# Adjacency tiles built from 16-bit one-hot rows and a weight in three 16-bit pieces, with the building in other steps

## What was changed

The one-hot rows are 16-bit (BF16) and stored with the 8 pairs of a batch innermost, against a counter tile `steps` repeated 8 times. The float32 weight is split at the start into three 16-bit pieces that add up to it, and the key row is multiplied by each; `make` then runs three 16-bit matmuls a pair that accumulate in PSUM, in place of one in float32. The batches are made after groups 0 to 2 and the tile is applied after groups 3 to 7; the last group comes after the application, and VectorE prepares the batches by the table HOT_AT. The factor `good`, which was multiplied into the pairs' weights, is applied when the output is copied.

```diff
--- before
+++ after
@@ -43,8 +43,9 @@
 assert FAST * GC <= NCH and SLOTS == 4 and G % SLOTS == 0 and NT % (G - 1) == 0
 AHEAD = 4
 assert BATCHES == G and BATCHES % AHEAD == 0 and PAIRS + AHEAD * PB <= RUNS * P
-BUILD_AT = {1: (0, 1, 2), 2: (3, 4, 5), 3: (6, 7)}
-APPLY_AT = {4: (0, 13), 5: (13, 25), 6: (25, 37), 7: (37, 49)}
+BUILD_AT = {0: (0, 1), 1: (2, 3, 4), 2: (5, 6, 7)}
+APPLY_AT = {3: (0, 10), 4: (10, 20), 5: (20, 30), 6: (30, 40), 7: (40, 49)}
+HOT_AT = {0: (4, 5), 1: (6, 7), 4: (8,), 5: (9,), 6: (10,), 7: (11,)}
 
 HEADS, DH = 8, 64
 INNER = HEADS * DH
@@ -301,19 +303,27 @@
             step(nc.vector.scalar_tensor_tensor(slot_key, slot_key, float(NT), high, ALU.mult, ALU.add))
             step(nc.vector.scalar_tensor_tensor(slot_low, high, -float(P), run_src, ALU.mult, ALU.add))
             mark.slots = step.n
+            for k in range(RUNS):
+                n = min(P, PAIRS + AHEAD * PB - k * P)
+                full, left = fields_psum[:, k % 2, 2 * P:2 * P + n], rest[:, k % 2, 0:n]
+                high_ew, mid_ew, low_ew = (m.pair_ew[:, piece, k * P:k * P + n] for piece in range(3))
+                dve.wait_ge(high_out, k + 1)
+                nc.vector.tensor_tensor(left, full, high_ew, ALU.subtract).then_inc(rest_out, 1)
+                dve.wait_ge(rest_out, 2 * k + 1)
+                nc.vector.tensor_copy(mid_ew, left).then_inc(rest_out, 1)
+                dve.wait_ge(rest_out, 2 * k + 2)
+                nc.vector.tensor_tensor(low_ew, left, mid_ew, ALU.subtract).then_inc(fields_out, 1)
 
             dve.wait_ge(bad_summed, 1)
             step(nc.vector.tensor_reduce(bad[:, :], bad_psum[:, 0:8], AX, ALU.add))
             step(nc.vector.tensor_scalar(m.bad[:, :], bad[:, :], 1.0, None, ALU.min))
-            step(nc.vector.tensor_scalar(good[:, :], m.bad[:, :], -1.0, 1.0, ALU.mult, ALU.add))
+            step(nc.vector.tensor_scalar(m.good[:, :], m.bad[:, :], -1.0, 1.0, ALU.mult, ALU.add))
             step(nc.vector.tensor_scalar(count_f[:, :], m.bad[0:1, :], float(NG - 1), 1.0, ALU.mult, ALU.add))
             step(nc.vector.tensor_copy(m.general[:, :], count_f[:, :]))
             dve.wait_ge(pool_step, mark.dst)
             step(nc.vector.scalar_tensor_tensor(m.ew[:, :], m.dst[:, :], float(ND), m.ew[:, :], ALU.is_ge, ALU.mult))
-            step(nc.vector.tensor_scalar(m.ew[:, :], m.ew[:, :], good[:, :], None, ALU.mult))
+            step(nc.vector.tensor_scalar(m.ew[:, :], m.ew[:, :], m.good[:, :], None, ALU.mult))
             mark.weights = step.n
-            dve.wait_ge(fields_out, RUNS)
-            step(nc.vector.tensor_scalar(m.pair_ew[:, :], m.pair_ew[:, :], good[:, :], None, ALU.mult))
 
         @block.sync
         def _(sp):
@@ -376,7 +386,7 @@
                 n = min(P, PAIRS + AHEAD * PB - k * P)
                 turned_fields = fields_psum[:, k % 2, 0:3 * P].rearrange("p (f e) -> p f e", f=3)
                 act.activation(m.keys[:, :, k * P:k * P + n], turned_fields[:, 0:2, 0:n], ACT.Copy)
-                act.activation(m.pair_ew[:, k * P:k * P + n], turned_fields[:, 2, 0:n], ACT.Copy).then_inc(fields_out, 1)
+                act.activation(m.pair_ew[:, 0, k * P:k * P + n], turned_fields[:, 2, 0:n], ACT.Copy).then_inc(high_out, 1)
 
         @block.gpsimd
         def _(pool):
@@ -390,6 +400,7 @@
             mark.ident = step.n
             step(pool.iota(iota_i[:, :], [[1, P]], base=0, channel_multiplier=0))
             step(pool.tensor_copy(m.iota[:, :], iota_i[:, :]))
+            step(pool.tensor_copy(m.steps[:, :, :], m.iota[:, :].unsqueeze(2).to_broadcast([P, P, PB])))
             step(pool.iota(offsets_i[:, :], [[W, N // W + 2]], base=0, channel_multiplier=0))
             step(pool.tensor_copy(m.offsets[:, :], offsets_i[:, :]))
             step(pool.memset(m.ones[:, :], 1.0))
@@ -653,7 +664,7 @@
 
             def copy_out(t):
                 act.wait_ge(out_ready, t + 1)
-                nc.scalar.activation(out_sb[:, :], out, ACT.Copy).then_inc(out_copied, 1)
+                nc.scalar.activation(out_sb[:, :], out, ACT.Copy, scale=m.good[:, :]).then_inc(out_copied, 1)
 
             def square(t, s):
                 act.wait_ge(k.kv_ready, t + 1)
@@ -701,12 +712,13 @@
 
             def make(t, i):
 
-                pe.wait_ge(k.hot_ready, t * BATCHES + (i + 1))
+                pe.wait_ge(k.hot_ready, t * BATCHES + (i + 2))
                 pe.wait_ge(k.moved, t * BATCHES + (i + 1))
                 for q in range(PB):
                     at = q % (PB // 2) * KEYS
-                    last = nc.tensor.matmul(k.made[:, i % 2, q // (PB // 2), at:at + KEYS], k.low_hot[:, i % AHEAD, q, :],
-                                            k.key_hot[:, i % AHEAD, q, :], start=True, stop=True)
+                    for piece in range(3):
+                        last = nc.tensor.matmul(k.made[:, i % 2, q // (PB // 2), at:at + KEYS], k.low_hot[:, i % AHEAD, :, q],
+                                                k.key_hot[:, i % AHEAD, piece, :, q], start=piece == 0, stop=piece == 2)
                 last.then_inc(k.built, 1)
 
             def apply(t, s, a, b):
@@ -749,11 +761,13 @@
             if building:
                 with pe.Fori(0, T) as t:
                     for j in range(G):
-                        group(t * G + j, j)
+                        if j < G - 1:
+                            group(t * G + j, j)
                         for i in BUILD_AT.get(j, ()):
                             make(t, i)
                         if j in APPLY_AT:
                             apply(t, 0, *APPLY_AT[j])
+                    group(t * G + G - 1, G - 1)
                     turn(t)
             else:
                 pe.wait_ge(cleared, 1)
@@ -834,16 +848,15 @@
                 dve.wait_ge(k.built, t * BATCHES + (i + 1))
 
                 def field(f, width):
-                    part = m.pair_ew[:, pairs] if f == 2 else m.keys[:, f:f + 1, pairs].squeeze(1)
-                    return part.unsqueeze(2).to_broadcast([P, PB, width])
-
-                def steps(width):
-                    return m.iota[:, 0:width].unsqueeze(1).to_broadcast([P, PB, width])
-                keys = k.key_hot[:, s, :, :]
-                nc.vector.tensor_tensor(keys, field(1, KEYS), steps(KEYS), ALU.is_equal).then_inc(k.hit, 1)
-                nc.vector.tensor_tensor(k.low_hot[:, s, :, :], field(0, P), steps(P), ALU.is_equal).then_inc(k.hit, 1)
+                    return m.keys[:, f:f + 1, pairs].to_broadcast([P, width, PB])
+                weights = m.pair_ew[:, :, pairs].unsqueeze(2).to_broadcast([P, 3, KEYS, PB])
+                hits = k.key_hit[:, :, :]
+                nc.vector.tensor_tensor(k.low_hot[:, s, :, :], field(0, P), m.steps[:, :, :], ALU.is_equal).then_inc(k.hit, 1)
+                dve.wait_ge(k.hot_ready, t * BATCHES + (i + 1))
+                nc.vector.tensor_tensor(hits, field(1, KEYS), m.steps[:, 0:KEYS, :], ALU.is_equal).then_inc(k.hit, 1)
                 dve.wait_ge(k.hit, t * (2 * BATCHES) + (2 * i + 2))
-                nc.vector.tensor_tensor(keys, keys, field(2, KEYS), ALU.mult).then_inc(k.hot_ready, 1)
+                nc.vector.tensor_tensor(k.key_hot[:, s, :, :, :], hits.unsqueeze(1).to_broadcast([P, 3, KEYS, PB]), weights, ALU.mult)\
+                    .then_inc(k.hot_ready, 1)
 
             def add_dense(t):
                 dve.wait_ge(turned_ready, t + 1)
@@ -884,12 +897,14 @@
                     .then_inc(k.centred, 1)
             if building:
                 dve.sem_inc(k.built, AHEAD)
+                dve.sem_inc(k.hot_ready, 1)
                 for i in range(AHEAD):
                     hot(0, i)
                 with dve.Fori(0, T) as t:
                     for j in range(G):
                         select(t * G + (j + 1), (j + 1) % SLOTS)
-                        hot(t, AHEAD + j)
+                        for i in HOT_AT.get(j, ()):
+                            hot(t, i)
                         add(t * G + j, j)
                     add_dense(t)
             else:
@@ -965,8 +980,9 @@
 
 
     k = Named()
-    k.low_hot = sb("low_hot", [P, AHEAD, PB, P])
-    k.key_hot = sb("key_hot", [P, AHEAD, PB, KEYS])
+    k.low_hot = sb("low_hot", [P, AHEAD, P, PB], BF16)
+    k.key_hot = sb("key_hot", [P, AHEAD, 3, KEYS, PB], BF16)
+    k.key_hit = sb("key_hit", [P, KEYS, PB], BF16)
     k.made = ps("made", [P, 2, 2, NODE_CHUNK])
     k.hit, k.hot_ready, k.built, k.moved, k.adj_free, k.adj_stored = (
         sem(n) for n in "hit hot_ready built moved adj_free adj_stored".split())
@@ -1866,7 +1883,8 @@
                     with ExitStack() as building:
                         bsb, _, _ = make_tools(nc, building)
                         m.keys = bsb("keys", [P, 2, PAIRS + AHEAD * PB], BF16)
-                        m.pair_ew = bsb("pair_ew", [P, PAIRS + AHEAD * PB])
+                        m.pair_ew = bsb("pair_ew", [P, 3, PAIRS + AHEAD * PB], BF16)
+                        m.steps = bsb("steps", [P, P, PB], BF16)
```

(8 more changed lines are left out.)

## What the kernel has to compute

```python
def _hconv(x, src, dst, ew, w1, b1, w2, b2, g, b):     # N = 6250 nodes, C = 256 channels, 206250 edges
    h = relu(x @ w1 + b1)
    msg = ew[:, None] * h[src]
    agg = segment_sum(msg, dst, num_segments=N)
    h = agg @ w2 + b2
    return relu(_bn(h, g, b))

def _L0_gnn_ref(x, edge_index, ew, ...):               # x is the layer-normed input
    h = relu(_bn(_hconv(x, src, dst, ew, ...c1), ...))
    h = _hconv(h, src, dst, ew, ...c2)
    return relu(_bn(h, ...) + x)
```

## Baseline

| what | value |
|---|---|
| median time (3 runs) | 4172.72 us (4167.99 to 4188.3) |
| profiled execution | 4173.17 us, span 4171.6 us |
| PE, PEld busy | 3576.9 us (86%), 3336.6 us (80%) |
| DVE, POOL, ACT busy | 2169.4 us (52%), 2114.7 us (51%), 800.6 us (19%) |
| mean granted TensorE clock | 0.911 of full speed |

### Profiler output for the unedited kernel

How to read it: one execution, slowest core, us unless ns; L and a number is a source line. 1 busy time by engine, 2 the same in 40 slices (tenths; PEclk the granted TensorE clock), 3 DMA queues, 4 the chain that set the end, 5 groups by cost and what they waited for, 6 DMA issues and landing times. The chain is left out here.

```text
span 4171.6 us, 70682 instructions
## 1 busy us (share of the span) xinstructions
PE 3576.9 (86%) x22183; PEld 3336.6 (80%) x22184; DVE 2169.4 (52%) x5241; ACT 800.6 (19%) x1466; POOL 2114.7 (51%) x1904
## 2 busy tenths in 40 slices
PE   0689999999999999679999999999857659989990
PEld 0589999999999999358898888888826559989990
DVE  5765566555665556453333333333356646666655
ACT  0211111111111011431010101010054423333331
POOL 1176766767666676036666666666502521121144
PEclk9889999999999999789999999999977679999995
DMA  3443444433444343354554454444323431112136
GB/s 115 146 134 114 128 131 132 134 115 126 132 132 129 118 129 122 121 208 154 177 173 157 157 177 166 158 160 160 103 106 129 137 124 60 58 60 73 42 100 194
DMA packets 234277, 541.39 MB, mean 130 GB/s; under 512 B 45721, under 2 KB 132664, under 8 KB 230624
## 3 DMA queue, kind: packets, MB, share of 16 engines
q0 software_dynamic: 92416, 254.60, 20.6%
q1 hardware_dynamic: 137693, 281.47, 18.6%
q10 hardware_dynamic: 4072, 4.40, 0.3%
HBM read 384.73 MB, written 155.56 MB: 130 GB/s over the span
## 5 line engine op out<-in xcount | busy, mean ns | idle before, releaser
L629 POOL DMA_INDIRECT sb_build_rows<-h,sb_build_idx x800 | 1005.5, 1257 | 462.2 <-issue 231.7
L629 POOL DMA_INDIRECT sb_reload_rows<-h,sb_reload_idx x800 | 770.1, 963 | 533.6 <-DVE sb_reload_idx L812 313.2
L722 PE MATMUL ps_reload_out<-sb_h,sb_reload_adj 128*128 128x256 f32 x2450 | 595.0, 395 | 0.0
L722 PEld LDWEIGHTS ps_reload_out<-sb_h,sb_reload_adj 128*128 128x128 f32 x2450 | 561.3, 304 | 21.1 <-issue 11.7
L722 PE MATMUL ps_build_out<-sb_h,sb_build_adj 128*128 128x256 f32 x2450 | 573.1, 390 | 0.0
L722 PEld LDWEIGHTS ps_build_out<-sb_h,sb_build_adj 128*128 128x128 f32 x2450 | 548.8, 305 | 0.0
L698 PE MATMUL ps_build_part<-sb_build_sel,sb_build_rows 128*128 128x64 f32 x3200 | 422.2, 289 | 63.4 <-DMA sb_build_rows<-h,sb_build_idx 29.2
L698 PEld LDWEIGHTS ps_build_part<-sb_build_sel,sb_build_rows 128*128 128x128 f32 x3200 | 412.3, 206 | 78.3 <-issue 76.0
L708 PE MATMUL ps_build_made<-sb_build_key_hot,sb_build_low_hot 128*128 128x98 f32 x3200 | 442.6, 306 | 8.1 <-DVE sb_build_key_hot L846 8.1
L708 PEld LDWEIGHTS ps_build_made<-sb_build_key_hot,sb_build_low_hot 128*128 128x128 f32 x3200 | 434.0, 222 | 9.4 <-DVE sb_build_key_hot L846 9.4
L698 PEld LDWEIGHTS ps_reload_part<-sb_reload_sel,sb_reload_rows 128*128 128x128 f32 x3200 | 387.0, 193 | 31.9 <-issue 28.0
(11 more groups left out here) (314 smaller groups left out, 4963.0 us busy)
## 6 DMA issues: line engine op xcount, KB each, us to landing
adj<-sb_build_adj SPq DMA_DIRECT2D x200, 392.0 KB
sb_reload_adj<-adj SPq DMA_DIRECT2D x25, 3136.0 KB, 11.5
sb_raw<-W POOLq DMA_DIRECT2D x14, 1024.0 KB, 7.1
sb_ex_x<-routed SPq DMA_DIRECT2D x54, 256.0 KB, 2.7
expert_out<-sb_ex_y SPq DMA_DIRECT2D x52, 256.0 KB, 2.2
sb_build_rows<-h,sb_build_idx POOLq DMA_INDIRECT x800, 2.8
sb_reload_rows<-h,sb_reload_idx POOLq DMA_INDIRECT x800, 2.8
h<-sb_h SPq DMA_DIRECT2D x98, 128.0 KB, 1.7
```

The costliest lines, as they stand in the source:

```text
L629: pool.indirect_dma_start(rows[:, s, c, :], None, d.h[:, :], bass.IndirectOffsetOnAxis(ap=idx[:, s, c:c + 1], axis=0)).then_inc(gathered[s ...
L722: last = nc.tensor.matmul(out, blocks(s)[:, :, i], m.h[:, i, :], start=i == 0, stop=i == NT - 1)
```

## Expected

TensorE was taken to set the pace in the first convolution's 25 steps. A gain of 25 x 3.6 = 90 us, less about 8 us for splitting the weight, gave 4090 us, between 3990 and 4200.

## On the chip

Run time went up by 11.3%.

The changed kernel takes 4645.2 us (median of 4 runs, 4644.94 to 4652.82) against 4171.23 us before (median of 4 runs, the 3 of the table above and one more): 1.1133 times as long, 95% interval 1.1108 to 1.1158. The span of the profiled execution is 4643.6 us, 472.0 us more than before. Measured from the first to the last matmul of the groups, the first convolution went from 1448.5 us (219.3 to 1667.8) to 1941.9 us (231.6 to 2173.5), +493.4. The work ahead of it grew by 12.3 us, and the second convolution, whose code differs only in the factor `good` at the copy of its output, went from 1163.4 to 1130.0 us, -33.4. Together that is +472.3 us: what has to be explained lies in the first convolution.

A forecast was written before the change was run, and what follows sets the result against it.

The forecast's parts named there:

- A 16-bit pass would take about 80 ns: Making the adjacency, first convolution: three 80 ns passes, 0.24 us a pair against 0.236, at full clock hardly a change.
- The other side: Making: three loads each pay the strided load's full 100 ns, 0.36 us a pair, about 4280 us; slower given 0.19.
- The clock falls behind TensorE's waits: First convolution steps: after a 1.5 us wait TensorE's clock falls to 0.82, then 0.67, costing about 0.5 + 2.6 us.
- The new order removes the wait for the selection and the slow clock behind it: First convolution: removes about 4.6 us a step, new waits give back 1; 25 x 3.6 = 90 us gained.
- VectorE's rows take nearly half: One-hot rows on VectorE: nearly half the time each, some 2.5 us a batch in place of 3.2, despite three products.
- Splitting the weight: At the start of the kernel: 13 short chains split the weight, costing about 8 us.

## Looking back

### Why the change made the kernel slower, and where the prediction failed

**The main cause.** A pass is one matmul with the load of its weights; the moving rows are the operand that streams past those weights, here the key row. With the pairs innermost, TensorE reads the moving rows of a 16-bit pass with 16 bytes from one column to the next (strided), and a pass of 98 columns then takes 184 ns, about 1.9 ns a column, at the full clock and at half of it alike. With three passes for each of 1600 pairs, making the adjacency takes 881.4 us; in the float32 kernel with the new order alone it takes 377.5. When the moving rows alone were stored without gaps, a pass took 64 ns at full clock; when the weights alone were, it still took 178 ns (one run each). With gaps in neither, three passes a pair took 266 us in all, 47 ns each in a stretch at full clock (in that kernel all three passes read the high piece of the weight, and the other pieces are left out). For TensorE, three 16-bit passes would thus have been cheaper than one float32 matmul; their layout made them dear. The Trainium skill's page Advanced Engine Details and Errata, section SBUF Cachelines, says that SBUF has cachelines of 16 bytes and that a different line for each access brings a performance penalty. The moving rows agree, 184 ns with the 16-byte step and 47 without; the 1.9 ns a column is the runs' own number.

**The second cost is the clock.** While TensorE works on strided moving rows without a pause, its granted clock falls from 1.00 to 0.50, that is from 2.4 to 1.2 GHz, and comes back only in the application, where the tile is applied to `h`. The passes lose nothing by it, but the float32 work between and behind them does: a group of 512 edges takes 3.5 us instead of 1.9. Against the float32 kernel with the new order alone, the groups cost 120 us more (503.1 and 382.9) and the application 45 us (617.9 and 572.8). That the strided rows bring it about was shown from three sides: with gapless moving rows the clock rose from 0.50 to 0.96 during the passes; with gaps in neither operand it stayed at 1.00 while making; and with a single strided pass a pair (the high piece alone, the others left out) it still fell. Whether it is the step or the slow pace of the passes that brings the clock down, no run separates.

**The ledger.** The new order alone, with float32 rows: 4007.6 us. Add 504 for making (881.4 - 377.5), 120 for the groups, 45 for the application, and 11 at the start: 4688. Take away 37 for the second convolution (1166.7 with the new order alone, 1130.0 now), and it is 4651, beside 4645 measured.

Point by point:

- *A 16-bit pass would take about 80 ns, so making would cost at full clock hardly more or less than before.* This is the step that failed: 184 ns, 0.55 us a pair instead of 0.24. It took half the float32 pass (59 ns of 118) for the load and added a little for the step. It weighed the step by the weight loads, where the profile had a strided example, and had no row on strided moving data, which the runs show to be the dear side. At 25 steps of 64 pairs the error is 497 us, more than the whole loss.
- *The other side: each of the three loads pays the 100 ns by which a strided load exceeded a contiguous one, 0.36 us a pair, 4280 us.* The right place, but the wrong operand, and too small: 0.55 us a pair was measured. Its sum does not follow either: 59 and 100 ns three times are 0.48 us a pair, and the time would have been some 4470 us.
- *The clock falls behind TensorE's waits, and without the waits it stays up.* It held for float32 work: the new order alone ran at 1.00 from 300 to 1300 us, without a wait. It was incomplete, for in the changed kernel TensorE waits for nothing in the same stretch either and its clock is 0.70.
- *The new order removes the wait for the selection and the slow clock behind it, 3.6 us a step, 90 us.* The mechanism was right and the term too small: alone the order gave 0.9615 of the time, some 160 us, and the first convolution fell from 1448.5 to 1276.9 us, 6.9 us a step. One step had been read, 4.6 us, and 1 us put aside for new waits that did not come. Over 1000 us of the stage before, TensorE is idle for 3.7% and its clock is at 0.93, together about 6 us of a 57.5 us step, although the waits for selections alone are 1.1 us a step there and not 1.5; the new order leaves neither.
- *VectorE's rows take nearly half, 2.5 us a batch.* Right: 687, 558 and 1384 ns, 2.63 us for three products. It hangs on the pairs being innermost: pair by pair, with the repeated source value innermost, the same 16-bit rows take 1217 ns. The Trainium skill's page VectorE: DVE Perf Modes, section What auto-detection actually checks, says that the engine takes its double-rate mode for 16-bit data if every tensor is 16-bit with a step of 1; the two times, 687 and 1217 ns, agree.
- *Splitting the weight costs 8 us at the start.* The first convolution starts 12.3 us later; what of that is the splitting was not isolated.

**The second convolution** is 33 us shorter: TensorE's waits for selections, 20.2 us before, are gone, and its granted clock there is 1.00 in place of 0.99, which is worth about 12 us of 1163. The selections came late where VectorE stood idle ahead of them, 71.5 us in 22 pauses for which the trace has no releaser ("issue"); of the changed kernel's 804 selections there, one such pause of 0.2 us is left. The pages show what else differs, the DMA queue that brings instructions (queue, packets, MB, share; before, then after):

```profile
q14 instruction: 80, 0.66, 0.0%
q14 instruction: 31, 0.25, 0.0%
```

With the new order alone there are again 80 packets and 73.5 us of such pauses, and the convolution took 1166.7 us; in all five other variants of the changed kernel there are 30 packets and 0.2 us. Before, these packets come in all through the second convolution, five every two steps; in the changed kernel none comes in between 2434 and 3450 us. So the pauses go with instructions that are loaded again while the loop runs. That the loading causes them is argued and not shown, and so is why the new code needs less of it.

What stays open: what moving rows cost at steps other than 16 bytes, and a layout that serves both engines, which was not tried.

### What to carry to other kernels

A layout that halves VectorE's time on 16-bit rows can more than double TensorE's: find out, for each engine that touches a tile, what its innermost read becomes, and count moving columns and weight columns apart. A price that no row of the profile shows is better bounded by the worst case than estimated near the best. Where a change joins a new order to a new layout, time them apart: here the order alone was worth 4%, and the 16-bit rows in their layout took back four times that.

### What the runs showed of the hardware that was not expected

- Strided moving data have a price in time and not in clocks: 16-bit columns 16 bytes apart take 184 ns for 98 columns at 2.4 and at 1.2 GHz; gapless they take 47 ns at full clock and 89 ns at half. The same step in the weights alone costs 17 ns a pass at full clock (64 beside 47) and 2 at half (91 beside 89).
- The granted clock can fall to half on an engine that is busy without a break, if what keeps it busy are such passes.
- VectorE writing 16-bit values 256 or 196 bytes apart takes 4774 ns for 1024 elements and 11135 ns for 2352, about 4.7 ns each, where gapless rows of 1024 take 687 ns.
